# A graph kernel with its attention weights made between the lots of the chunk before

## The diff under test

In `gat_edges` the weights of a chunk are made in 13 pieces, piece n of the next chunk behind lot n of this one, for chunks 1 to 14; the first and the last chunk make theirs in one go as before. The ring has 124 slots in place of 104, three gather semaphores in place of two, and the source scores of a chunk are copied out of the ring (`s_col`) once the whole chunk is gathered, in piece 4. In `aggregate_rows` (gin and gcn sums) the `hot` matrices of four lots around the last gathered tile are made some 90 lots earlier, in buffers of their own. In the gcn sum ScalarE writes the accumulator's first values (bias times a factor), and VectorE adds the 49 blocks of `h`, one in each of lots 8 to 56. The layer norms get mean and variance of all their blocks from seven wide instructions in place of one `bn_aggr` for each block.

The sums and the norms:

```diff
 def aggregate_rows(k, c, ed, name, table, acc, width, plan=None, end=None):
     with ExitStack() as own:
         NQ, Q, NH, NP2, NBATCH = 22, HQ, 3, 3, PAIRS // HQ
+        EARLY, ENDS = NBATCH // 2, (TILES - 1) // Q
+        late = 4
...
-        hot = [k.sb(f"{name}_hot{j}", Q * P, ctx=own) for j in range(NH)]
+        hot = [k.sb(f"{name}_hot{j}", Q * P, ctx=own) for j in range(NH + late)]
+        premade = lambda b: ENDS <= b < ENDS + late
+        hot_of = lambda b: hot[NH + b - ENDS if premade(b) else b % NH]
...
                 @block.scalar
                 def _(e):
+                    end.first_scalar(e, filled)
                     end.scalar(e, added)
...
-                    e.wait_ge(*hot_made.at(b + 1))
+                    e.wait_ge(*(end_made.at(b - ENDS + 1) if premade(b) else hot_made.at(b + 1 - (late if b > ENDS else 0))))
...
-                        m = e.matmul(sums(b, n), hot[b % NH][:, n * P:(n + 1) * P],
+                        m = e.matmul(sums(b, n), hot_of(b)[:, n * P:(n + 1) * P],
...
-                if end:
-                    end.first_vector(e, filled)
-                else:
+                if not end:
...
+                def make(b, made):
+                    e.tensor_tensor(
+                        hot_of(b)[:, :].rearrange("p (t n) -> p t n", n=P),
+                        c["node_iota"][:, :].unsqueeze(1).to_broadcast([P, Q, P]),
+                        over(ed["local"][:, b * Q:(b + 1) * Q], P), ALU.is_equal).then_inc(*made.up())
+
                 for i in range(NBATCH + 1):
-                    if i < NBATCH:
+                    if i < NBATCH and not premade(i):
                         if i >= NH:
                             e.wait_ge(*product.at(i - NH + 1))
-                        e.tensor_tensor(
-                            hot[i % NH][:, :].rearrange("p (t n) -> p t n", n=P),
-                            c["node_iota"][:, :].unsqueeze(1).to_broadcast([P, Q, P]),
-                            over(ed["local"][:, i * Q:(i + 1) * Q], P), ALU.is_equal).then_inc(*hot_made.up())
+                        make(i, hot_made)
+                    if EARLY <= i < EARLY + late:
+                        make(ENDS + i - EARLY, end_made)
+                    if end and OWN_AT <= i < OWN_AT + NB:
+                        end.own_vector(e, i - OWN_AT, chained, added)
                     b = i - 1
                     if b >= 0:
                         if b * Q % BATCH == 0:
...
+def moments_vector(e, raw, mean, var, dve, done):
+
+    r = lambda j: raw.rearrange("p (b o) -> p b o", o=6)[:, :, j]
+    spread, both = r(0), r(3)
+    e.tensor_tensor(mean, r(1), r(4), ALU.add).then_inc(*dve.up())
+    e.tensor_tensor(var, r(1), r(4), ALU.subtract).then_inc(*dve.up())
+    e.tensor_tensor(both, r(2), r(5), ALU.add).then_inc(*dve.up())
+    e.wait_ge(*dve.now())
+    e.tensor_scalar(mean, mean, 0.5, None, ALU.mult).then_inc(*dve.up())
+    e.tensor_scalar(both, both, 1.0 / F, LN_EPS, ALU.mult, ALU.add).then_inc(*dve.up())
+    e.scalar_tensor_tensor(out=spread, in0=var, scalar=0.25, in1=var, op0=ALU.mult, op1=ALU.mult).then_inc(*dve.up())
+    e.wait_ge(*dve.now())
+    e.tensor_tensor(var, spread, both, ALU.add).then_inc(*done.up())
...
     def vary_vector(self, e, q):
+        lo, hi = self.blocks(q)
         e.wait_ge(*self.dve.now())
-        for b in range(*self.blocks(q)):
-            e.bn_aggr(self.mv[:, 2 * b:2 * b + 2], self.raw[:, 6 * b:6 * b + 6]).then_inc(*self.dve.up())
-        e.wait_ge(*self.dve.now())
-        e.tensor_scalar(self.moment(q, 1), self.moment(q, 1), LN_EPS, None, ALU.add).then_inc(*self.varied.up())
+        moments_vector(e, self.raw[:, 6 * lo:6 * hi], self.moment(q, 0), self.moment(q, 1), self.dve, self.varied)
```

`gat_edges`, TensorE and GpSimd:

```diff
         NH, NP2, U = 3, 3, CT // GR
-        ring = sb("ring", 2 * CT * TROW)
+        SLOTS, LOTS, RT = 3, CT // HQ, 124
+        ring = sb("ring", RT * TROW)
...
-        got, placed = k.slots("pool_dma", 2), k.slots("placed", 2)
...
-        part = lambda cn: ring3[:, (cn % 2) * CT:(cn % 2 + 1) * CT, :]
+
+        def sources(cn):
+            at = cn * CT % RT
+            first = min(CT, RT - at)
+            return [(slice(a, b), ring3[:, lo:lo + b - a, F + 1])
+                    for a, b, lo in ((0, first, at), (first, CT, 0)) if a < b]
+
+        alone = lambda cn: cn in (0, CHUNKS - 1)
...
+                    if i >= RT and i % HQ == 0:
+                        e.wait_ge(*product.at((i - RT) // HQ + 1))
+                    at = i % RT * TROW
...
             @block.tensor
             def _(e):
-                for cn in range(CHUNKS):
+                def weights_at(cn, n):
                     lo = cn * CT
-                    for u in range(cn * U, (cn + 1) * U):
+                    if 1 <= n <= U:
+                        u = cn * U + n - 1
                         at = k.regs(ENG.PE, ed["blk3_row"], u * GR, GR, (NB - 1) * 3)
-                        if cn and u == cn * U:
+                        if cn and n == 1:
                             e.wait_ge(*slotted.at(cn))
                         e.wait_ge(*spread_made.at(u + 1))
-                        for n in range(GR):
-                            t = u * GR + n - lo
-                            m = e.matmul(bank_d[:, 3 * t:3 * t + 3], spread[u % 2][:, n * P:(n + 1) * P],
-                                         d_parts[:, bass.ds(at[n], 3)], start=True, stop=True)
+                        for j in range(GR):
+                            t = u * GR + j - lo
+                            m = e.matmul(bank_d[:, 3 * t:3 * t + 3], spread[u % 2][:, j * P:(j + 1) * P],
+                                         d_parts[:, bass.ds(at[j], 3)], start=True, stop=True)
                         m.then_inc(*expanded.up())
-                    e.wait_ge(*got[cn % 2].at((cn // 2 + 1) * CT, 16))
-                    if cn:
-                        e.wait_ge(*ready.at(cn))
...
+                    if n == U:
+                        if cn:
+                            e.wait_ge(*ready.at(cn))
+                        e.transpose(turned[:, 0:P], ed["local"][:, lo:lo + CT], c["ident"][:, :])
+                        e.wait_ge(*sourced.at(cn + 1))
+                        e.transpose(turned[:, P:2 * P], s_col[:, :], c["ident"][:, :]).then_inc(*turned_in.up())
+                    if n == 7:
+                        e.wait_ge(*scanned.at(cn + 1))
+                        for to, col in ((row_f, fwd[:, P - 1:P]), (row_b, bwd[:, 0:1]), (row_w, whole[:, :])):
+                            m = e.matmul(to, col, c["ident"][0:CT, 0:CT], start=True, stop=True)
+                        m.then_inc(*rowed.up())
+                    if n == 9:
+                        e.wait_ge(*carried.at(cn + 1))
+                        for j in range(2):
+                            m = e.matmul(col_c[:, j:j + 1], carry_row[:, j * CT:(j + 1) * CT], c["ones"][0:1, 0:1],
+                                         start=True, stop=True)
+                        m.then_inc(*coled.up())
+                    if n == 11:
+                        e.wait_ge(*highest.at(cn + 1))
+                        e.transpose(high_t, high[:, :], c["ident"][0:CT, 0:CT]).then_inc(*slotted.up())
+
+                for cn in range(CHUNKS):
+                    if alone(cn):
+                        for n in range(LOTS):
+                            weights_at(cn, n)
                     e.wait_ge(*ratioed.at(cn + 1))
                     e.wait_ge(*weighed.at(2 * cn + 2))
                     e.matmul(ratio_t, c["ones"][0:1, :], ratio[:, 0:2], start=True, stop=True).then_inc(*ratio_in.up())
                     e.wait_ge(*ready.at(cn + 1))
-                    for q in range(lo // HQ, (lo + CT) // HQ):
+                    for lot in range(LOTS):
...
                         m.then_inc(*product.up())
+                        if cn + 1 < CHUNKS and not alone(cn + 1):
+                            weights_at(cn + 1, lot)
```

`gat_edges`, VectorE (`weights_at` of VectorE; what is left out is the old body, moved into the pieces):

```diff
-                def spread_tiles(cn):
-                    for u in range(cn * U, (cn + 1) * U):
+                def weights_at(cn, n):
+                    lo = cn * CT
+                    join = ed["join"][:, lo:lo + CT + 1]
+                    if n < U:
+                        u = cn * U + n
                         e.wait_ge(*placed[u % 2].at(u // 2 + 1, 16))
                         if u >= 2:
                             e.wait_ge(*expanded.at(u - 1))
                         e.tensor_scalar(spread[u % 2][:, :], place[u % 2][:, :], c["slot_col"][:, 0:1], None, ALU.is_equal
                                         ).then_inc(*spread_made.up())
-
-                def weights(cn):
-                    lo, rows = cn * CT, part(cn)
-                    join = ed["join"][:, lo:lo + CT + 1]
-                    e.wait_ge(*turned_in.at(cn + 1))
-                    then(e.tensor_copy(turn[:, :], turned))
-                    then(e.tensor_tensor(step[:, 1:P], lt[:, 1:P], lt[:, 0:P - 1], ALU.not_equal))
```

(154 more changed lines are left out.)

39 lines of the change are left out of this document (removed).

## The program it belongs to

```python
x = layernorm(x + gin(x))       # segment_sum(x[src], dst), two linear layers with batch norm
x = layernorm(x + gat2(x))      # twice:
    e = leaky_relu(s[src] + d[dst], 0.2)
    m = segment_max(e, dst)
    ex = exp(e - m[dst])
    out = segment_sum(g[src] * (ex / z[dst])[:, None], dst) + bias
x = layernorm(x + rel(x))       # attention over four edge types, then a feed-forward part
x = layernorm(x + gcn(x))       # relu(segment_sum(h[src] * norm[:, None], dst) + b)
```

## Baseline

| | before |
|---|---|
| median of 3 runs | 10105.15 us (10099.03 to 10138.54) |
| profiled execution, its own time | 10110.79 us |
| its span | 10109.0 us |
| PE busy (matmuls) | 5130.0 us, 51% |
| DVE busy | 5150.0 us, 51% |
| ACT busy | 1933.0 us, 19% |
| POOL busy | 5718.9 us, 57% |

### Its profile

One profiled execution on the slowest core, in us unless ns is written; L12 is line 12 of the kernel. 1 busy time (PEld: TensorE's weight loads), 2 busy tenths in 40 slices (PEclk: granted clock), 3 DMA queues, 4 the chain that ended last, 5 costly groups with the idle time before them and its releaser, 6 DMA issues. The chain is left out here.

```text
span 10109.0 us, 93849 instructions
## 1 busy us (share of the span) xinstructions
PE 5130.0 (51%) x23669; PEld 3312.4 (33%) x23669; DVE 5150.0 (51%) x19781; ACT 1933.0 (19%) x4950; POOL 5718.9 (57%) x5712
## 2 busy tenths in 40 slices
PE   2223422333332333349777777877767777722223
PEld 2222312232222222234322222222237666622222
DVE  3333533333343333367677777777766666632324
ACT  0000111111111111131022222222234444410001
POOL 6676345555525555521366666666656666367674
PEclk6555655555565555569898998898889999855566
DMA  2111122222222222228766677676656666311111
GB/s 64 47 47 46 27 55 57 53 58 56 53 53 53 54 56 57 59 60 332 252 209 204 204 210 207 205 208 201 199 157 178 178 178 179 86 49 47 45 48 42
DMA packets 434054, 1155.53 MB, mean 114 GB/s; under 512 B 106021, under 2 KB 147333, under 8 KB 420601
## 3 DMA queue, kind: packets, MB, share of 16 engines
q0 software_dynamic: 295984, 849.83, 31.3%
q1 hardware_dynamic: 123068, 275.08, 8.0%
q10 hardware_dynamic: 14476, 24.62, 0.8%
HBM read 1016.58 MB, written 132.52 MB: 114 GB/s over the span
## 5 line engine op out<-in xcount | busy, mean ns | idle before, releaser
L918 POOL DMA_INDIRECT gat_ring<-gat_table,psrc_idx x1664 | 1634.0, 982 | 1587.5 <-PE bank L971 563.6
L971 PE MATMUL bank<-gat_ring,gat_hot 128*128 128x130 f32 x3328 | 682.7, 372 | 1121.4 <-issue 635.8
L576 DVE TENSOR_TENSOR acc<-acc,bank 128x129 f32 (+1 forms) x1664 | 479.6, 288 | 1501.5 <-remote 1180.5
L1875 POOL DMA_INDIRECT pair<-right_table,idx_r_idx x782 | 790.8, 1011 | 568.7 <-issue 186.9
L1090 DVE TENSOR_TENSOR acc<-acc,bank 128x130 f32 x1664 | 482.7, 290 | 1175.5 <-remote 886.1
L2026 POOL DMA_INDIRECT msg<-left_table,pidx_idx x832 | 800.1, 962 | 484.4 <-issue 209.2
L1875 POOL DMA_INDIRECT acc<-left_table,idx_l_idx x782 | 809.9, 1036 | 425.7 <-issue 235.3
L514 POOL DMA_INDIRECT gcn_sum_ring<-gcn_table,src_idx x782 | 808.5, 1034 | 352.8 <-issue 231.3
L971 PEld LDWEIGHTS bank<-gat_ring,gat_hot 128*128 128x128 f32 x3328 | 595.8, 269 | 1202.5 <-issue 673.7
L514 POOL DMA_INDIRECT gin_sum_ring<-in_x,src_idx x782 | 768.4, 983 | 363.6 <-issue 228.6
L1937 ACT ACTIVATE positive<-acc 128x512 f32<-128x512 f32 x782 | 492.5, 630 | 2004.4 <-DVE acc L1965 1365.3
(11 more groups left out here) (537 smaller groups left out, 9486.1 us busy)
## 6 DMA issues: line engine op xcount, KB each, us to landing
gat_place<-local_rows SPq DMA_DIRECT2D x128, 416.0 KB
left_table<-rel_out SPq DMA_DIRECT2D x49, 1032.0 KB, 5.2
right_table<-rel_out SPq DMA_DIRECT2D x49, 1032.0 KB, 3.9
feat<-attr_rows SPq DMA_DIRECT2D x194, 256.0 KB
gat_ring<-gat_table,psrc_idx POOLq DMA_INDIRECT x1664
types<-type_rows SPq DMA_DIRECT2D x98, 256.0 KB
msg<-left_table,pidx_idx POOLq DMA_INDIRECT x832
gin_sum_ring<-in_x,src_idx POOLq DMA_INDIRECT x782
```

The costliest lines, as they stand in the source:

```text
L918: e.indirect_dma_start(ring[:, at:at + TROW], None, table[:, :], bass.IndirectOffsetOnAxis(ap=ed["psrc"][:, i:i + 1], axis=0)).then_inc(*g ...
L971: m = e.matmul(sums_of(q, n), hot[q % NH][:, n * P:(n + 1) * P], ring[:, at:at + TROW], start=True, stop=True)
L1875: e.indirect_dma_start(to[j % NG][:, n * LROW:(n + 1) * LROW], None, tab[:, :], bass.IndirectOffsetOnAxis(ap=idx[:, i:i + 1], axis=0)).the ...
```

## Timing with the edit

Faster: a run takes 5.1% less time than it did.

The kernel after the change takes 9579.74 us (median of 9 runs, 9569.31 to 9603.08), beside 10096.53 us for the kernel before on the same chip (10 runs). The ratio is 0.9485, with a 95% interval of 0.9467 to 0.9503: 517 us faster.

The account below looks back on a forecast made before the run. In the gat layers neither TensorE nor VectorE is full; GpSimd stands still about 25 us a chunk. Saving 17 us in 14 chunks of two layers (476 us), plus small savings, gave likeliest 9,620 us, 8 in 10 between 9,430 and 9,840.

Parts of the forecast that it names:

- The chunk of 77 us: Gat layers: one chunk of 52 tiles falls from 94 to 77 us, saving 476 us over 14 chunks of two layers.
- the floor of 65: Gat layers: 52 gathers, each 0.94 us and starting 0.30 us after the last, need 65 us a chunk; not expected.
- the ring's stalls: Gat layers: when the lots' work lags, the full ring stops GpSimd, which lets that work recover; no size given.
- the crawl: Gat layers: lots run slowly while GpSimd gathers; VectorE's adds idle 30 us a chunk on an unnamed wait, which stays.
- the loop: Gat layers: the lots' repeated products and adds, lengthened by weights' work and register loads; 1.76 us a lot without gathers.
- VectorE's 10.7 us of weights a chunk: Gat layers: VectorE's work on the weights, 10.7 us a chunk, now comes among the lots' adds.
- four register loads of 3.1 us: Gat layers: TensorE's register loads for the spread tiles, four a chunk at 3.1 us each, come between products.
- The three smaller parts: Outside the gat edge stage: wide moments save 5 us net, ready-made weight matrices 5 us, ScalarE's first values nothing.
- The way to a slower kernel: Gat layers: fixed slow price per lot plus the weights' hops, 98 us a chunk, 10,215 us; slower given 0.03.

## Afterwards

### Why the prediction was right

**The main cause.** The kernel became 517 us faster because GpSimd no longer stands still while attention weights are made. Before, each chunk of 52 tiles made its weights in one go, and the ring of gathered rows freed no slot meanwhile: GpSimd waited 563.6 us for TensorE's products in the two gat layers. With the weights of the next chunk made in pieces between the lots it waited 26.4 us for them. With the unnamed waits, which are the ring too, the ring cost GpSimd 736.7 us before and 254.2 us after. Two runs isolate this. With the weights in one go and the longer ring kept, the kernel took 10118.12 us, and the waits were back at 548.8 us. With the pieces and the old ring of 104 slots it took 9577.14 us, as fast as the change.

**The chunk of 77 us.** The prediction took a chunk in mid-layer from 94 to 77 us, saving 17 us in each of 28 chunks, 476 us. Measured in mid-layer, a chunk went from 93.0 to 74.8 us. All that GpSimd spent on the gathers of both gat layers, its waits on the ring among it, fell by 472 us. The mechanism and the size were right, but the 77 us were put between the floor of 65 and the 94 of before without a sum that gives them, and one of the terms named for them turned out to be nothing (below). That they came within 2 us is partly luck.

From the first gather of the gat layers to the first of the relation layer the kernel lost 503 us. Beside the 472 us, the wait ahead of the second layer's first gather fell by 16 us (162.9 to 146.5 us; it holds the end of the first layer), the stretch from the second layer's last gather to VectorE's last add by 10 us (95.6 us, from 4370.4 to 4466.0 us, to 85.7 us, from 3882.1 to 3967.8 us), and that from there to the relation layer's first gather by 5 us (464.5 to 459.3 us). The prediction had no term for the first two of these.

**Why not the floor of 65 us.** The prediction held that the other engines crawl while GpSimd gathers, and that the ring's stalls, which remain, would keep a chunk above 65 us. That was right: 254.2 us of ring waits remain, 8 us a chunk, and VectorE's unnamed idle time before its adds stayed as forecast (886.1 us before, 837.4 us after, in both layers). A piece of the timeline of the kernel after shows the crawl (start us, length, engine, line, operation, idle before it):

```profile
2050.62 0.40 ACT L1033 ACTIVATE gat_ring<-gat_ring,gat_wt 128x129 f32<-128x129 f32 x1 [0.30 <-issue]
...
2051.32 0.40 ACT L1033 ACTIVATE gat_ring<-gat_ring,gat_wt 128x129 f32<-128x129 f32 x1 [0.30 <-issue]
...
2052.71 0.40 ACT L1033 ACTIVATE gat_ring<-gat_ring,gat_wt 128x129 f32<-128x129 f32 x1 [0.98 <-issue]
...
2054.83 0.38 PE L1017 MATMUL bank<-gat_ring,gat_hot 128*128 128x130 f32 x1 [1.72 <-issue]
...
2056.93 0.38 PE L1017 MATMUL bank<-gat_ring,gat_hot 128*128 128x130 f32 x1 [1.73 <-issue]
...
2058.34 0.95 POOL L953 DMA_INDIRECT gat_ring<-gat_table,psrc_idx  x1 [0.31 <-issue]
2059.73 0.38 PE L1017 MATMUL bank<-gat_ring,gat_hot 128*128 128x130 f32 x1 [2.42 <-issue]
...
2061.83 0.38 PE L1017 MATMUL bank<-gat_ring,gat_hot 128*128 128x130 f32 x1 [1.73 <-issue]
2062.83 1.27 DVE L1148 TENSOR_TENSOR acc<-acc,bank 128x130 f32 x4 [17.52 <-PE bank L1017]
2062.97 0.95 POOL L953 DMA_INDIRECT gat_ring<-gat_table,psrc_idx  x1 [3.68 <-PE bank L1017]
```

ScalarE's and TensorE's instructions wait for nothing named, and start 0.7, 1.4, 2.1 or 2.8 us apart, with work of 0.4 us. One lot of products takes from 2051.4 to 2062.2 us in this way, VectorE idles 17.52 us for it, and GpSimd, whose ring is full, 3.68 us. Then lots run at full pace for a while. Without gathers there is no crawl. In the last sum of the kernel after, VectorE's adds follow each other at 1.77 us behind the last gather (at 9507.8 us), and before the change at 1.76 us:

```profile
9522.20 1.26 DVE L589 TENSOR_TENSOR acc<-acc,bank 128x128 f32 x4
...
9523.97 1.25 DVE L589 TENSOR_TENSOR acc<-acc,bank 128x128 f32 x4
...
9525.74 1.25 DVE L589 TENSOR_TENSOR acc<-acc,bank 128x128 f32 x4
```

The prediction also said that the full ring, when it stops GpSimd, frees the loop again. The trace bears this out. Here ScalarE and TensorE come back to full pace together, at 1838.1 us. GpSimd has stood for over 4 us by then, and gathers again 0.5 us later:

```profile
1838.09 2.45 ACT L1033 ACTIVATE gat_ring<-gat_ring,gat_wt 128x129 f32<-128x129 f32 x8 [0.98 <-issue]
...
1838.12 1.88 PE L1017 MATMUL bank<-gat_ring,gat_hot 128*128 128x130 f32 x7 [1.02 <-issue]
...
1838.64 0.95 POOL L953 DMA_INDIRECT gat_ring<-gat_table,psrc_idx  x1 [5.20 <-remote]
```

Of the 32 rows of scalings, 28 have such a slow stretch. In 22 of them ScalarE is back at full pace before the row ends, and in all 22 GpSimd had then stood at the full ring for 2.4 us or longer and gathered again 0.3 to 0.6 us later. None of the 22 ended while gathers went on. So the stall is a part of the loop: a slow stretch lasts until GpSimd stands for some us, and such pauses are what a chunk costs above the floor. This is read from the order of events in the trace; no run forces such a pause.

**What joins the loop.** The prediction counted VectorE's 10.7 us of weights a chunk and TensorE's four register loads of 3.1 us as work that lengthens the loop. The second is a wrong term: without these 128 loads (333 us in sum) the kernel took 9567.24 us, 0.9487 of the kernel before (the change: 0.9485), where up to 9 us a chunk (288 us) could have come off. The same holds for VectorE's register loads ahead of its adds: without them the ratio was 0.9488. In both of these runs, and in the one with the old ring, a chunk in mid-layer took 74.7 to 75.2 us, as after the change. A loop in which the slow stretch lasts until GpSimd stands would act so, whatever the single engines have to do in it. VectorE's 10.7 us of weights were not tried by themselves.

**The three smaller parts.** The prediction gave 5 us to the wide moments, 5 us to the ready-made weight matrices and nothing to the first values by ScalarE. With the edge stage of the gat layers as it was before and all three of these parts, the ratio to the kernel before was 0.9997 (0.9978 to 1.0016), so 10 us can't be told from nothing. For the moments the trace shows both: in the feed-forward part before (busy us, mean ns, idle), and then one group of the kernel after on the timeline,

```profile
L2315 DVE TENSOR_SCALAR ffn_mv<-ffn_mv 128x28 f32<-128x28 f32 (+1 forms) x6 | 1.5, 257 | 0.2
```

```profile
8242.71 0.21 DVE L604 TENSOR_TENSOR ffn_mv<-ffn_raw 128x28 f32<-128x28 f32 x1
8242.84 1.29 DVE L605 TENSOR_TENSOR ffn_mv<-ffn_raw 128x28 f32<-128x28 f32 x1
8244.06 1.30 DVE L606 TENSOR_TENSOR ffn_raw<-ffn_raw 128x28 f32<-128x28 f32 x1
8245.39 1.16 DVE L608 TENSOR_SCALAR ffn_mv<-ffn_mv 128x28 f32<-128x28 f32 x1
```

Six groups of these seven instructions were busy 13.8 us in sum, beside 10.4 + 1.5 = 11.9 us for the aggregations and additions they replace. The median of each wide instruction is about 0.2 us, near 1.4 us a group as estimated, but in this one group, in which five of the seven took 1.16 to 1.30 us, the saving of the other five was lost. The ready-made matrices are below what these traces resolve: from the last gather to the last add of the last sum passed 53.3 us before (10018.0 to 10071.3), 43.1 us after (9507.8 to 9550.9), and 27.1 to 63.6 us in the six runs that share this code with the kernel after. The two profiled executions differ by another 18 us outside the stage above; 8 us of that is one gather of the last sum, which took 9.41 us in the kernel before.

**The way to a slower kernel.** The prediction saw one. It needed a crawl of a fixed price per lot, with the weights' steps on top, 98 us a chunk. The measured 74.8 us of a chunk in mid-layer rule it out: the crawl is tied to the time in which GpSimd gathers, and the steps of the weights fit beside it.

**What stays open** is what makes the other engines crawl. With gathers of 16 in place of 130 columns the DMA share halved (0.28 to 0.14), and the ring waits stayed (294.7 us beside 254.2): the bytes don't set the price, while the rows and packets, whose number stayed, may. With no register loads before VectorE's adds, their unnamed idle time stayed (814.1 us beside 837.4), and so did the time (ratio 0.9488). The idle time does move between the engines: ScalarE's before its scalings was 384.5 us after the change, 258.7 us with narrow gathers and 213.6 us without TensorE's register loads, but VectorE's rose to 904.9 and 955.7 us, and the ring waits didn't fall. So none of these is the cause of the whole. The port between VectorE and GpSimd doesn't account for it either: the Trainium skill says, in "SBUF — State Buffer", section "SBUF: two separate sides", that on the engines' side only the port pair shared by VectorE and GpSimd is contended, and that TensorE and ScalarE never wait on anyone. By that rule the port could at most hold VectorE, but the timeline above shows TensorE and ScalarE crawling too. A slow supply of instructions, or something in GpSimd's writing of the gathers' descriptors that the engines share, were not tried.

### What to carry to other kernels

When a producer feeds a ring and the consumer stops between batches for a preparing step, look at the producer's wait, not at the step: here the step's 30 us cost GpSimd 25 us a chunk, and 18 of them came back by doing the next batch's step in pieces between the lots. A longer ring alone brought nothing, since a consumer that is no faster than the producer leaves any ring full. Put the wait for the next batch's data deep enough into the current batch that the producer still has slots ahead of it. And count the floor from the producer's own pace (1.25 us a gather), then leave room above it for stalls that more overlap does not remove; here they were 10 us in the 75 of a chunk in mid-layer.

### What the runs showed of the hardware

- While GpSimd issued gathers back to back, ScalarE fell out of its full pace of 0.3 us from start to start, with nothing named to wait for. Of the 467 steps within its rows of scalings that were slower, 430 were 0.70 or 1.40 us long, in stretches of 7 to 43 us. Single products of TensorE kept to the same grid in the timeline above; elsewhere TensorE stood for up to 15.40 us between two groups at full pace. Such a stretch of ScalarE ended only with its row or while GpSimd stood. In the kernel before, the 52 scalings of a chunk in mid-layer ran in one row in 15.35 us. Over both layers the idle time before them went from 10.9 us to 384.5 us. ScalarE's part of this costs nothing that shows: in the run without TensorE's register loads it was 213.6 us, and the time was the same.
- A gather of 16 columns kept GpSimd as long as one of 130: 1645.0 us beside 1647.1 us for 1664. The Trainium skill says in "Perfetto Trace Analysis", section "DMA Instruction — SWDGE (GPSIMD)", that the profiler's end of such an instruction is when the descriptors are generated, and not when the data has moved. By that rule the width doesn't show in the duration, and the trace agrees.
